# Split norms in the attention loop, ten expert planes instead of eight, and half-length VectorE instructions in a transformer block with mixture of experts

### Which function is being tuned?

```python
# x: 16 x 256 x 128 float32 (4,096 tokens of 128)
def attention(x):                      # after a layer norm
    xa = x @ (W_attn + lora).T
    xa = batch_norm(xa)                # mean and variance over all tokens
    q, k, v = split(xa, 3)
    y = softmax(causal(q @ k.T * scale)) @ v
    return y @ W_proj.T @ (W_proj + lora).T

def ffn(h):                            # after a layer norm
    scores = softmax(h @ gate_w.T).T               # 16 x 4096
    weight, idx = top_k(scores, 512)               # per expert
    xg = h[idx]
    eo = ((gelu(xg @ Wg.T) * (xg @ Wu.T)) @ Wd.T) * weight
    out = zeros.at[idx].add(eo)                    # sum over experts
    return out + (gelu(h @ Sg.T) * (h @ Su.T)) @ Sd.T

x = x + layernorm(attention(layernorm(x)))
x = x + layernorm(ffn(layernorm(x)))
```

### What was edited?

- In the attention loop the joined power of four columns becomes two of two columns (one for the attention's norm, one for the following norm of the same block), a step of the pipeline is taken out, the squared sums move from GpSimd to VectorE, and the rows of the last three blocks are normed on VectorE. GpSimd's constants that only the ranks need move behind the loop. The score's softmax, transposes and the search's preparation start earlier and in parts.
- Experts 10, 11, 12 and 14 each get a plane of their own: ten planes instead of eight. Two planes are zeroed at the start of the kernel. The reads of a plane wait for single segments, and the sums stand two experts sooner in VectorE's program.
- VectorE's plane sums and low weight parts are each issued as two instructions of 512 columns instead of one of 1,024.

```diff
-    SHARES = ((0, 1), (2, 3), (4, 5), (6, 7), (8, 9), (10, 11), (12, 14), (13, 15))
+    SHARES = ((0, 1), (2, 3), (4, 5), (6, 7), (8, 9), (10,), (11,), (12,), (14,), (13, 15))
...
+        EARLY_ZEROS = 2
...
-        SOFT_STEP = B + 3
+        SOFT_STEP = B + 1
+        ON_VECTOR = B - 3
...
# SyncE
+            sp.wait_ge(zeros_set, 1)
+            for m in range(EARLY_ZEROS):
+                for b in range(2):
+                    zero(m, 2 * b, 2 * b + 2)
...
-                need(sp, plane_added, 4 * (m - 1))
                 for seg in range(4):
+                    if m >= 2:
+                        sp.wait_ge(plane_added, 4 * (m - 2) + seg + 1)
...
# GpSimd, the attention loop (now ahead of slot_row, slot_col, scan_keep and rank_steps)
+            def body(h, k):
+                s4 = stage(h, k, 4, B)
+                if s4 and not (isinstance(s4[0], int) and s4[0] >= ON_VECTOR):
+                    n, hh, kk = s4
+                    pool.wait_ge(norm_var, n + 1)
...
+                    nc.gpsimd.tensor_tensor(xr[:, kk, :, :], x_sb[:, ds(2 * n, 2), :],
+                                            mv2[:, kk, :, 0:1].to_broadcast([P, 2, D]),
+                                            ALU.subtract).then_inc(xr_less_mean, 1)
...
+                if s := stage(h, k, 3, B):
+                    n, _, kk = s
+                    pool.wait_ge(norm_var, n + 1)
+
+                    need(pool, xr_ready, n - 1)
+                    nc.gpsimd.tensor_tensor(norm_rstd[:, kk, :], norm_veps[:, kk, :], neg_half[:, 0:2],
+                                            ALU.pow).then_inc(norm_pow, 1)
+                if s := stage(h, k, 2, B):
+                    n, _, kk = s
...
+                    nc.gpsimd.tensor_tensor(f_veps[:, kk, :], square_sum[:, kk, :], eps_psum2[:, kk, :],
+                                            ALU.add).then_inc(f_var, 1)
+                    pool.wait_ge(f_var, n + 1)
+
+                    need(pool, x2_ready, 2 * n - 2)
+                    nc.gpsimd.tensor_tensor(f_rstd[:, kk, :], f_veps[:, kk, :], neg_half[:, 0:2],
+                                            ALU.pow).then_inc(f_pow, 1)
...
-                if s := stage(h, k, 1, B):
-                    n, _, kk = s
-                    pool.wait_ge(exp_done, 2 * n + 2)
...
-                    for j in range(2):
-                        nc.gpsimd.tensor_scalar(eps_psum2[:, kk, j:j + 1], psums[:, kk, j:j + 1], psums[:, kk, j:j + 1], EPS,
-                                                ALU.mult, ALU.mult).then_inc(psums_squared, 1)
...
-                    nc.gpsimd.tensor_tensor(rstd2[:, kk, :], veps2[:, kk, :], neg_half[:, 0:4],
-                                            ALU.pow).then_inc(norm_pow, 1)
...
# VectorE, the attention loop
+                    dve.wait_ge(exp_done, 2 * n + 2)
+                    nc.vector.scalar_tensor_tensor(out=eps_psum2[:, kk, :], in0=psums[:, kk, :], scalar=EPS,
+                                                   in1=psums[:, kk, :], op0=ALU.mult, op1=ALU.mult).then_inc(psums_squared, 1)
+                s4 = stage(h, k, 4, B)
+                if s4 and isinstance(s4[0], int) and s4[0] >= ON_VECTOR:
...
+                    for j in range(2):
+                        last = nc.vector.tensor_scalar(xr[:, kk, j, :], x_sb[:, 2 * n + j, :], mv2[:, kk, j, 0:1],
+                                                       norm_rstd[:, kk, j:j + 1], ALU.subtract, ALU.mult)
+                    last.then_inc(xr_ready, 1)
...
# TensorE, scores
-            for p in range(2):
-                pe.wait_ge(soft_dve[p], 5)
-            for a in range(4):
+            pe.wait_ge(soft_dve[0], 5)
+            for a in range(3):
...
+            pe.wait_ge(soft_dve[1], 5)
+            nc.tensor.transpose(bank[7][:, 0:P], score[:, 24:32, :].rearrange("p t e -> p (t e)"),
+                                ident[:, :]).then_inc(score_turned, 1)
...
# VectorE, the expert stage
-                nc.vector.tensor_tensor(hsum[:, t, :], hsum[:, t, :], arrived[m % 2][:, t, :],
-                                        ALU.add).then_inc(plane_added, 1)
+                for t in (slice(8 * seg, 8 * seg + 4), slice(8 * seg + 4, 8 * seg + 8)):
+                    last = nc.vector.tensor_tensor(hsum[:, t, :], hsum[:, t, :], arrived[m % 2][:, t, :], ALU.add)
+                last.then_inc(plane_added, 1)
...
-                nc.vector.scalar_tensor_tensor(out=w_gu_lo[:, k, :], in0=w_gu[:, k, :], scalar=W_UP,
-                                               in1=w_gu_hi[:, k, :], op0=ALU.mult,
-                                               op1=ALU.subtract).then_inc(gu_lo_ready, 1)
+                for cols in (slice(0, GU // 2), slice(GU // 2, GU)):
+                    last = nc.vector.scalar_tensor_tensor(out=w_gu_lo[:, k, cols], in0=w_gu[:, k, cols], scalar=W_UP,
+                                                          in1=w_gu_hi[:, k, cols], op0=ALU.mult, op1=ALU.subtract)
+                last.then_inc(gu_lo_ready, 1)
...
-            ADD_AFTER = 6
             ADDS = {}
             for m in range(NPL - 1):
-                if closing(m) + ADD_AFTER <= E:
-                    for seg in range(4):
-                        ADDS.setdefault(closing(m) + ADD_AFTER + seg // 2, []).append((m, seg))
+                for seg in range(4):
+                    ADDS.setdefault(closing(m) + 4 + (seg + 2) // 4, []).append((m, seg))
```

More of the change, by code:

```diff
@@ L179, in build @@
         mv2 = sb("mv2", [P, 2, 2, 2])
-        veps2 = sb("veps2", [P, 2, 4])
-        rstd2 = sb("rstd2", [P, 2, 4])
+        f_veps = sb("f_veps", [P, 2, 2])
+        f_rstd = sb("f_rstd", [P, 2, 2])
+        norm_veps = sb("norm_veps", [P, 2, 2])
+        norm_rstd = sb("norm_rstd", [P, 2, 2])
         fin_stat = sb("fin_stat", [P, NT, 6])
@@ L293, in build @@
         f_var = sem("f_var")
+        f_pow = sem("f_pow")
         norm_pow = sem("norm_pow")
@@ L412, in _, with zero @@
                 sp.dma_start(w_down[:, e, :], w_experts[e, :, GU:]).then_inc(down_loaded[e], 16)
+            def zero(m, lo, hi):
+                rows = planes[m].rearrange("(q r) d -> q (r d)", q=P).rearrange("q (b n) -> q b n", n=1024)
+                sp.dma_start(rows[:, lo:hi, :], zeros.unsqueeze(1).to_broadcast([P, hi - lo, 1024])).then_inc(zeroed, 16)
+            sp.wait_ge(zeros_set, 1)
+            for m in range(EARLY_ZEROS):
+                for b in range(2):
+                    zero(m, 2 * b, 2 * b + 2)
             def load_now(n, k):
@@ L431, in body @@
                     sp.dma_start(xT[:, ds(256 * n, 256)], xrT[:, kk, :]).then_inc(xrT_kept[kk], 16)
-            def zero(m, lo, hi):
-                rows = planes[m].rearrange("(q r) d -> q (r d)", q=P).rearrange("q (b n) -> q b n", n=1024)
-                sp.dma_start(rows[:, lo:hi, :], zeros.unsqueeze(1).to_broadcast([P, hi - lo, 1024])).then_inc(zeroed, 16)
             sp.wait_ge(xT_ready, NG)
@@ L448, in _ @@
                          table.rearrange("(p j) r -> p j r", j=32)[:, :, D:ROW]).then_inc(chunks_loaded, 16)
-            sp.wait_ge(zeros_set, 1)
-            for m in range(NPL):
+            for m in range(EARLY_ZEROS, NPL):
                 for b in range(2):
@@ L479, in _ @@
             sp.wait_ge(scattered[(E - 1) % OB], 16 * NS * (E // OB))
-            sp.wait_ge(plane_added, 4 * (NPL - 2))
             for i, (lo, hi) in enumerate(LAST_LOADS):
+                sp.wait_ge(plane_added, 4 * (NPL - 3) + (hi + 7) // 8)
                 sp.dma_start(arrived[(NPL - 1) % 2][:, lo:hi, :], planes_v[NPL - 1][:, lo:hi, :]).then_inc(sum_loaded[i], 16)
@@ L559, in _ @@
             step(nc.gpsimd.memset(least_count[:, 1, 2:3], 2.0 * CAP - TOK))
+            pool.sem_inc(consts_ready, 1)
+            def body(h, k):
[3 more added lines that the diff above has]
+                    pool.wait_ge(norm_var, n + 1)
+                    need(pool, xr_turned, n - 1)
+                    need(pool, xr_stored[kk], 16 * hh)
+                    nc.gpsimd.tensor_tensor(xr[:, kk, :, :], x_sb[:, ds(2 * n, 2), :],
+                                            mv2[:, kk, :, 0:1].to_broadcast([P, 2, D]),
+                                            ALU.subtract).then_inc(xr_less_mean, 1)
+                    pool.wait_ge(xr_less_mean, n + 1)
+                    pool.wait_ge(norm_pow, n + 1)
+                    nc.gpsimd.tensor_tensor(xr[:, kk, :, :], xr[:, kk, :, :],
+                                            norm_rstd[:, kk, :].unsqueeze(2).to_broadcast([P, 2, D]),
+                                            ALU.mult).then_inc(xr_ready, 1)
+                if s := stage(h, k, 3, B):
[6 more added lines that the diff above has]
+                    n, _, kk = s
+                    pool.wait_ge(f_squared, 2 * n + 2)
+                    pool.wait_ge(psums_squared, n + 1)
+                    nc.gpsimd.tensor_tensor(f_veps[:, kk, :], square_sum[:, kk, :], eps_psum2[:, kk, :],
[4 more added lines that the diff above has]
```

(127 more changed lines are left out.)

### Where does the old version spend its time?

How to read it: one execution, slowest core, us unless ns; L and a number is a source line. 1 busy time by engine, 2 the same in 40 slices (tenths; PEclk the granted TensorE clock), 3 DMA queues, 4 the chain that set the end, 5 groups by cost and what they waited for, 6 DMA issues and landing times.

```text
span 392.2 us, 6441 instructions
## 1 busy us (share of the span) xinstructions
PE 316.9 (81%) x1843; PEld 222.1 (57%) x1843; DVE 254.8 (65%) x755; ACT 167.5 (43%) x416; POOL 264.8 (68%) x321
## 2 busy tenths in 40 slices
PE   3988899997478997889999999699769969832930
PEld 1976688886434555656666776466346526531410
DVE  5753376665698778747676667478447737683493
ACT  2652576675247985154444444134313414200074
POOL 4326688788523553477787788887878878887085
PEclk9996999998589999699999999889899969985995
DMA  8600123332249999335445596829565584727716
GB/s 242 221 28 14 41 69 108 101 114 82 94 48 389 401 406 406 144 107 185 141 118 138 189 273 200 263 48 345 117 201 187 137 279 62 245 45 222 240 32 182
DMA packets 47278, 67.30 MB, mean 172 GB/s; under 512 B 12624, under 2 KB 33104, under 8 KB 47248
## 3 DMA queue, kind: packets, MB, share of 16 engines
q1 hardware_dynamic: 39200, 57.16, 42.7%
q0 software_dynamic: 7680, 8.92, 11.3%
q10 hardware_dynamic: 368, 0.86, 0.7%
HBM read 37.30 MB, written 25.43 MB: 160 GB/s over the span
## 4 chain that ended last, share of the span: by engine, by line
PE 41%; POOL 27%; issue 12%; DVE 9%; DMA 6%; ACT 3%; POOLq 1%; ACTq 0%; DVEq 0%
POOL ffn_plane L652 12%; POOL xg L632 7%; PE bank L978 6%; PE bank L869 4%; PE bank L954 3%; PE bank L955 3%; PE bank L956 3%; PE bank L894 2%; PE bank L897 2%; PE bank L1024 2%; DMA ffn_plane<-eo,place 2%; PE bank L737 2%; DVE hits L1425 2%; POOL rstd L608 2%; DMA xg<-token_table,idx 1%
## 5 line engine op out<-in xcount | busy, mean ns | idle before, releaser
L652 POOL DMA_INDIRECT ffn_plane<-eo,place x64 | 91.1, 1424 | 19.8 <-issue 18.9
L632 POOL DMA_INDIRECT xg<-token_table,idx x64 | 70.0, 1094 | 23.7 <-issue 17.4
L1183 ACT ACTIVATE gelu<-bank 128x512 f32<-128x512 f32 x64 | 38.2, 597 | 85.8 <-PE bank L956 82.0
L978 PEld LDWEIGHTS bank<-w_down,hid 128*128 128x128 f32 x512 | 59.2, 192 | 5.9 <-issue 4.5
L978 PE MATMUL bank<-w_down,hid 128*128 128x128 f32 x512 | 60.2, 276 | 1.8 <-issue 1.7
L1568 DVE TENSOR_TENSOR hid<-gelu,bank 128x512 f32<-128x512 f32 x64 | 43.9, 686 | 20.9 <-PE bank L956 20.7
L954 PE MATMUL bank<-xgT_hi,w_gu_hi 128*128 128x512 f16 x128 | 51.6, 403 | 1.6 <-DVE xgT_lo L1542 1.6
L955 PE MATMUL bank<-xgT_lo,w_gu_hi 128*128 128x512 f16 x128 | 51.7, 404 | 0.0
L956 PE MATMUL bank<-xgT_hi,w_gu_lo 128*128 128x512 f16 x128 | 51.1, 399 | 0.0
L1542 DVE TENSOR_TENSOR xgT_lo<-bank,xgT_hi 128x512 f16<-128x512 f32 x16 | 11.1, 691 | 24.8 <-ACT xgT_hi L1178 24.8
L1208 ACT ACTIVATE xn<-bank,fin_less,fin_rstd 128x128 f32<-128x128 f32 x32 | 11.7, 464 | 34.8 <-POOL fin_less L677 34.8
(11 more groups left out here) (250 smaller groups left out, 712.0 us busy)
## 6 DMA issues: line engine op xcount, KB each, us to landing
ffn_plane<-hid SPq DMA_DIRECT2D x16, 1024.0 KB, 16.2
w_gu<-in_w_experts SPq DMA_DIRECT2D x16, 512.0 KB, 6.9
xT<-ffn_plane SPq DMA_DIRECT2D x16, 512.0 KB, 6.3
early<-ffn_plane SPq DMA_DIRECT2D x14, 512.0 KB, 6.3
w_down<-in_w_experts SPq DMA_DIRECT2D x16, 256.0 KB, 3.1
x_sb<-in_x SPq DMA_DIRECT2D x8, 256.0 KB, 4.8
xT_now<-xT SPq DMA_DIRECT2D x16, 128.0 KB, 2.0
token_table<-xr SPq DMA_DIRECT2D x16, 128.0 KB, 1.9
```

Of the source, the lines that this page charges most:

```text
L632: nc.gpsimd.indirect_dma_start(out=xg[:, k, t, :], out_offset=None, in_=table[:, :], in_offset=bass.IndirectOffsetOnAxis(ap=idx[:, n, t:t ...
L652: nc.gpsimd.indirect_dma_start(out=planes[plane_of(n)][:, :], out_offset=bass.IndirectOffsetOnAxis(ap=place[:, n, t:t + 1], axis=0), in_=e ...
L978: last = nc.tensor.matmul(made, hid[:, k, c, t * P:(t + 1) * P], w_down[:, k, c * P:(c + 1) * P], start=c == 0, stop=c == IC - 1)
L1183: nc.scalar.activation(gelu[:, c % 2, :], bank[2 + c % 2][:, :], ACT.Gelu, scale=1.0 / W_UP).then_inc(gelu_done, 1)
```

### What were the times without the change?

| what | before |
|---|---|
| median of 3 runs | 392.97 us (392.36 to 393.55) |
| the profiled execution | 393.98 us, span 392.2 us |
| mean granted TensorE clock | 0.903 of full speed |
| TensorE matmul busy | 316.9 us, 81% of the span |
| VectorE busy | 254.8 us, 65% |
| ScalarE busy | 167.5 us, 43% |
| GpSimd busy | 264.8 us, 68% |
| share of the chain that ended last | TensorE 41%, GpSimd 27%, issue 12%, VectorE 9%, DMA 6%, ScalarE 3% |

### What happened to the run time?

Change in run time: -2.3%.

The changed kernel took 383.76 us (median of 4 runs, 382.84 to 384.69) against 393.04 us before, a ratio of 0.9765 with a 95% interval of 0.9737 to 0.9793: 9.3 us less. The forecast of 373 us, 366 to 381, promised twice that.

A forecast was written before the change was run, and what follows sets the result against it. The prediction took GpSimd to bound the attention loop, by its chain of waits, and the expert stage, by nearly gapless gathers and scatters. Savings of 3 + 6 + 4.8 + 5 + 1, about 20 us, gave 373 us, range 366 to 381.

The forecast's parts named there:

- half-length instructions: Expert stage: VectorE's 1.2 us instructions hold GpSimd up; half the length gives back about 5 us over gathers and scatters together.
- start of the attention loop: GpSimd's constants moved behind the loop free 2.2 us; with the squared sums on VectorE about 3 us.
- plain scatters: Experts 11 and 14 open own planes: eight scatters go from adding (1.55 us) to plain writing (0.95 us), 4.8 us.
- turned scores: The turned scores behind the attention loop give 1 us.
- end of the attention loop: Drain from 89.41 to 103.6 us: the split power frees a block from the next block's step; about 6 of 14 us go.
- each microsecond: Expert stage: GpSimd issues 64 gathers and 64 scatters almost without a gap, so each microsecond taken from them comes off the end.
- strongest way to the other side: Plane sums two experts sooner wait on VectorE for unlanded scatters; nine waits of 2.6 us eat 23 us, giving 396 us.

### Why was the prediction wrong?

The main cause of the 9.3 us is VectorE's half-length instructions: put alone into the kernel before, they gave a ratio of 0.9852, 1.5% or 5.8 us (387.74 against 393.99 us in those rounds). The second cause is the attention part: alone it gave a ratio of 0.9917, 0.8% or 3.3 us (390.92 against 393.99 us). The two ratios multiplied, 0.9852 x 0.9917 = 0.9770, agree with the whole change's 0.9765. The two added planes gave nothing measurable: with them taken back out of the changed kernel the ratio was 0.9742 (0.9676 to 0.9808), not to be told from the change. The early zeroing, the waits for single segments and the earlier sums were not run by themselves; the product leaves nothing for them, within some 3 us either way (an estimate from the intervals).

The prediction added up 3 us from the start of the attention loop, 6 from its end, 4.8 from plain scatters, 5 from the half-length instructions and 1 from the turned scores, about 20 us. The two steps that failed are the end of the attention loop and the worth of the plain scatters: together 10.8 us were forecast of them, and nothing measurable came, which is as much as the whole miss of 10.5 us.

- **Half-length instructions, forecast 5 us: right.** GpSimd issues 128 gathers and scatters almost without a gap. In the kernel before, each of the 20 gathers that started during one of VectorE's 1.2 us instructions ended 0.82 to 0.92 us behind it and took up to 1.84 us; the others took 0.96 in the mean. Cut in two, the instructions hold it for less: 10.6 us of GpSimd time went in the kernel with this part alone, twice the forecast, and 5.8 us of that reached the end. The Trainium skill (SBUF — State Buffer, "Who interferes with whom") states that a VectorE instruction with two SBUF inputs contends with a GpSimd instruction that reads SBUF; its "Summary: rules for kernel authors" adds that the second of the two to issue is blocked until the first finishes. The trace agrees: both kinds that held the gathers, the plane sum and the low weight part, have two SBUF inputs, the gather reads its list of tokens there, and the held gathers ended 0.82 to 0.92 us behind the instruction. The section on who interferes also infers that a `tensor_tensor` doesn't stall a DMA that GpSimd issues; here a gather beside a plane sum, which is such an instruction, took 1.76 us instead of 0.95. Which step of the gather waits the trace doesn't show.
- **Start of the attention loop, forecast 3 us: right in kind, a third too large.** The first power starts 2.1 us sooner (44.60 against 46.72 us).
- **End of the attention loop, forecast 6 us: wrong, it gave nothing.** The prediction said that splitting the power would let a block pass without waiting for the next block's step. But GpSimd works in program order, and the second power of a block was put ahead of the first power of the next. The circle of first power, residual, statistics, variance, second power and next first power took 3.42 us per block, where the joined power had taken 2.8 to 3.2, and so ate the step that was taken out of the pipeline: from the end of the last exponentials to the last rows it took 12.6 us before and after, and the last rows came 2.0 us sooner, no more than the loop's start had won. With the two powers in the other order the next first power followed after 1.69 us, and that stretch fell to 11.2 us. So the order ate about 1.4 us, and the 6 us were not to be had by this path alone. The first gather moved by 0.25 us only, but its start differs by 1.9 us between profiles of one and the same program.
- **Scores and search, forecast 1 us: about right.** Between the last rows and the second count of the search another 1.4 us were won (2.0 us sooner at the rows, 3.4 at the count).
- **Plain scatters for experts 11 and 14, forecast 4.8 us: GpSimd's time was right, its worth was nil.** Taking the two added planes back out of the changed kernel added 6.0 us to the scatters, and yet its time could not be told from the changed kernel's. The prediction's premise failed here: that "each microsecond" off GpSimd comes off the end holds only while GpSimd ends the stage. With the planes, experts 11, 12 and 14 leave sums that VectorE adds only around and behind the last expert. GpSimd's last scatter came 14.8 us sooner than before, TensorE's final sums only 10.0. With these late sums left out, the kernel fell to 379.66 us, a ratio of 0.9635 against 0.9765. In that run the last scatter came 3.7 us sooner too, and GpSimd's wait of 2.65 us for VectorE to scale the last expert's result was gone: the late sums hold both the end and the scatters ahead of it.
- **The strongest way to the other side, plane sums waiting on VectorE for scatters not yet landed, didn't come.** VectorE waited 0.7 us in all for planes. What the place of the sums cost is another thing: a 2.49 us sum that stood ahead of the last expert's last hidden part on VectorE delayed TensorE's last down product (the one with Wd): it waited 2.60 us where it had waited 1.33.

The terms as measured are 2.1 + 0 + 1.4 us from the attention part, 5.8 from the halves and 0 from the planes. That they make 9.3 us is partly luck, as the interval of each ratio is 1.6 us or more to either side. What stays open is why the kernel with the powers in the other order had a ratio of 0.9683 against 0.9765: 1.4 us at its last rows are accounted for; the rest, which in its profile lies in the expert stage that the edit doesn't touch, is not.

### What carries over to other kernels?

Where GpSimd issues indirect DMAs back to back and sets the end, look at what VectorE runs beside them: here, cutting VectorE's instructions with two SBUF inputs in half shortened the mean gather from 1094 to 1007 ns without changing a gather. Before a saving on the engine that sets the end is counted in full, look up the next chain that reaches the same end: here VectorE's queue of sums stood close behind GpSimd's scatters, and of 14.8 us at the last scatter 10.0 reached the final sums. And before a joined operation is split to shorten a pipeline, look at the program order of its engine: here the later half stood ahead of the next block's earlier half, and the split gained nothing.

### What did the hardware show that was not expected?

A gather or scatter that GpSimd issued while VectorE ran a 1.2 us instruction with two SBUF inputs ended a nearly fixed time behind that instruction, wherever in it it had started: 0.82 to 0.92 us in all 20 such gathers of the kernel before. An adding scatter that nothing held took 1.55 us of GpSimd's time against 0.95 us for a plain one, with the same 128 rows. GpSimd's raising to a power took 0.70 us over two columns where it had taken 1.02 us over four, so splitting it made GpSimd's two powers 1.4 us per block. And in the changed kernel a wait of 2.60 us ahead of TensorE's last down product was followed by a granted clock of 0.5, 1.2 GHz, from 0.6 us behind the product's start on for 3.4 us, and the product took 5.45 us; before, the wait was 1.33 us, the clock stayed at full speed, 2.4 GHz, and the product took 3.81 us.
